# Another order of work in the opening and in the last attention iterations of a two-attention, two-feed-forward kernel

### Which function is being tuned?

```python
x = x + attn_a(layernorm(x))   # 16 sequences of 2048 x 1024, 16 heads of 64, rope on q and k, softmax, @ Wo.T
x = x + ffn(layernorm(x))      # one of 8 experts per sequence: gelu(x @ W1 + b1) @ W2 + b2, then @ Wo, 0.3 x, residual
x = x + attn_b(layernorm(x))   # causal linear attention in buckets of 64
x = x + ffn(layernorm(x))
```

### What was edited?

Five things. (1) GpSimd computes the deviation of tile 15 inside q's first rope, between its two products, and issues the second weight load after tile 10's deviation. (2) v's third block is no longer projected before the first scores; it is the filler of step 0, and q's blocks stand in steps 2, 9 and 16. (3) The ropes of k's third and fourth blocks are done by VectorE. (4) Three output products of the first sequence leave iterations 11 to 13 and stand in steps 1 to 11 of iteration 15; the four "f" flips stand in steps 4, 8, 14 and 16 in the order 2, 3, 0, 1, and tiles 2 and 3 are loaded in iteration 13; x tiles 4 to 6 of the feed-forward part are loaded between the last stores of output tiles. (5) The projections of iterations 1 to 5 and 11 to 14 have other step sizes.

```diff
         if it > 0:
-            put_unit(1, ("tr", it - 1, 1), 8)
+            put_unit(1 if it < 15 else 12, ("tr", it - 1, 1), 8)
         put_unit(17, ("tr", it, 0), 8)
         if it == 0:
-            put_unit(0, ("v", 0, 3), 8)
-            for g_, w in ((1, 1), (2, 2), (3, 15)):
+            for g_ in (2, 3):
+                put_unit(g_ - 2, ("v", 0, g_), 8)
+            for g_, w in ((1, 2), (2, 9), (3, 16)):
                 put_unit(w, ("q", 0, g_), 8)
-            project((3, 9, 18, 24), (4, 4), (4, 4), (4, 4))
+            project((3, 10, 18), (4, 4), (4, 4), (4, 4))
+            for a, w, sizes in (("k", 24, (3, 3, 2)), ("v", 27, (4, 4)), ("q", 29, (3, 3, 2))):
+                put_unit(w, (a, j, 3), *sizes)
         elif it < 6 or it == 14:
-            project((2, 9, 18, 25), (3, 3, 2), (4, 4), (4, 4))
+            for g_, w, long in ((0, 2, "kq"), (1, 10, "v" if it < 14 else ""), (2, 18, "kq"), (3, 26, "")):
+                for a in "kvq":
+                    w = put_unit(w, (a, j, g_), *((3, 3, 2) if a in long else (4, 4)))
...
         elif it < 14:
-            project((2, 9, 18, 25), (4, 4), (4, 4), (4, 4))
+            project((2, 9, 18), (4, 4), (4, 4), (4, 4))
+            for a, w in zip("kvq", (25, 27, 29) if it < 11 else (25, 28, 30)):
+                put_unit(w, (a, j, 3), *((4, 4) if w > 25 or it < 11 else (3, 3, 2)))
         else:
-            for k, w in enumerate((11, 13, 15, 16)):
+            for u, w in ((29, 1), (30, 5), (31, 9)):
+                put_unit(w, ("o", 0, u), 3, 3, 2)
+            for k, w in ((2, 4), (3, 8), (0, 14), (1, 16)):
                 put_unit(w, ("f", k), 8)
...
-    spare += [(it, w) for it in range(9, 14) for w in (0, 8, 15, 16, 24, 31) if (it, w) != (10, 16)]
+    spare += [(it, w) for it in range(9, 14) for w in (0, 8, 15, 16, 24, 31)
+              if (it, w) != (10, 16) and (it < 11 or w < 31)]
...
+    DVE_ROPED = [("k", 0, 2), ("k", 0, 3)]
...
-        if it == 15 and 6 <= w < 10:
+        if it == 14 and w in (8, 24):
+            return [(1, 2 + w // 24)]
+        if it == 15 and w in (6, 7):
             return [(1, w - 6)]
...
         for tt in range(13):
             pool_rstd(g, (n, 0, tt))
+            if tt == 10:
+                load_h(g, 1)
...
-        pool_rope(g, ("q", 0, 0))
-        pool_rstd(g, (n, 0, 15))
-        load_h(g, 1)
-        for g_ in range(1, NG):
-            pool_rope(g, ("k", 0, g_))
+        pool_rope(g, ("q", 0, 0), tile=(n, 0, 15))
+        pool_rope(g, ("k", 0, 1))
...
+            if (it, w % 32) in ((13, 4), (13, 12)):
+                k = (4, 12).index(w % 32) + 2
+                if k == 2:
+                    sy.wait_ge(sm["rdv"], V("rdv", (1, 0, "idx")))
+                stored(sy, (0, 0, k))
+                load_x(sy, 1, (1, k), f"ld{k + 4}", F_[1].xt[:, k, :], 0, k)
             if (it, w % 32) == (15, 1):
                 sy.wait_ge(sm["pv"], V("pv", 15 * NTL - 1))
-                for k in range(4):
+                for k in range(2):
...
         for u in range(15, 32, 2):
             sp_out_end(sy, 1, u)
+            if u > 25:
+                k = u // 2 - 9
+                stored(sy, (0, 1, k + 8))
+                load_x(sy, 1, (1, k), f_ld(k), F_[1].xt[:, k, :], 0, k)
...
-        for k in range(0 if n == 3 else 4, 8):
+        for k in range(0 if n == 3 else 7, 8):
...
-        first(("v", 0, 2))
         first(("k", 0, 3), 12, 13, 14, 15)
...
+    def dve_rope(v, unit):
+        i, sl = ROPED.index(unit), slice(unit[2] * 512, (unit[2] + 1) * 512)
+        roped(v, ROPED[i - 2])
+        v.tensor_tensor(rt1[:, i % 2, :], raw[i % 3][:], cos_t[:, sl], ALU.mult).then_inc(sm["rpd"], N("rpd"))
+        v.wait_ge(sm[f"sw{i % 3}"], V(f"sw{i % 3}", unit))
+        v.tensor_tensor(rt2[:, i % 2, :], rsw[i % 3][:], sin_t[:, sl], ALU.mult).then_inc(sm["rpd"], N("rpd"))
+        v.wait_ge(sm["rpd"], last("rpd"))
+        v.tensor_tensor(k_h[0][:, sl], rt1[:, i % 2, :], rt2[:, i % 2, :], ALU.add).then_inc(sm["rpd"], N("rpd", unit))
...
-        dve_unit(v, ("v", 0, 2))
         dve_unit(v, ("k", 0, 3))
+        for unit in DVE_ROPED:
+            dve_rope(v, unit)
```

More of the change, by code:

```diff
@@ L58 @@
     "rope",
+    "rpd",
     "fmm",
@@ L397, in emit @@
             SPARE[at], u = ("o", 0, u), u + 1
-    assert u == 32
+    assert u == 29
     PLAN = [plan(it) for it in range(NIT)]
@@ L405, in emit @@
             [("o", 1, 31)]]
-    FIRST = [("k", 0, 0), ("v", 0, 0), ("q", 0, 0), ("k", 0, 1), ("v", 0, 1), ("k", 0, 2), ("v", 0, 2), ("k", 0, 3)]
+    FIRST = [("k", 0, 0), ("v", 0, 0), ("q", 0, 0), ("k", 0, 1), ("v", 0, 1), ("k", 0, 2), ("k", 0, 3)]
     UNITS = FIRST + [PLAN[it][w][0] for it in range(NIT) for w in range(32) if w in PLAN[it] and PLAN[it][w][2] == 8
@@ L410, in emit, with roped @@
     PLACE_OF = {u: i for i, u in enumerate(UNITS)}
+    DVE_ROPED = [("k", 0, 2), ("k", 0, 3)]
+    def roped(e, unit):
+        sem = "rpd" if unit in DVE_ROPED else "rope"
+        e.wait_ge(sm[sem], V(sem, unit))
     def unit_bank(unit):
@@ L438, in ln_apply_at @@
             return [(0, 1, w // 4)]
-        if it == 15 and w == 9:
-            return [(1, 0)]
+        if it == 15 and w == 1:
+            return [(1, 2)]
         unit = ended(it * 32 + w) or (None,)
@@ L443, in ln_apply_at @@
             return [(0, 1, unit[1] + 2)]
-        return [(1, unit[1] + 1)] if unit[0] == "f" and unit[1] < 3 else []
+        return [(1, (unit[1] + 1) % 4)] if unit[0] == "f" and unit[1] != 1 else []
     def fillers(n):
@@ L518, in load_h, with pool_rope @@
             g.dma_start(w_h[p][:, i, :, :], src).then_inc(sm[f"h{nm}{p}"], N(f"h{nm}{p}", j, 16))
-    def pool_rope(g, unit):
+    def pool_rope(g, unit, tile=None):
         kind, j, g_ = unit
@@ L526, in pool_rope @@
         g.wait_ge(sm["fev"], V("fev", unit))
+        if i > 1 and ROPED[i - 2] in DVE_ROPED:
+            roped(g, ROPED[i - 2])
         g.tensor_tensor(rt1[:, i % 2, :], raw[i % 3][:], cos_t[:, sl], ALU.mult).then_inc(sm["rop"], N("rop"))
+        if tile is not None:
+            pool_rstd(g, tile)
         g.wait_ge(sm[f"sw{i % 3}"], V(f"sw{i % 3}", unit))
@@ L796, in sp_attn_a @@
                 load_router(sy, 1, 0)
-            if (it, w % 32) == (14, 24):
-                for i in range(4):
+            if (it, w % 32) in ((14, 24), (15, 14)):
+                for i in range(2) if it == 14 else range(2, 4):
                     stored(sy, (0, 0, o_tile(0, 24 + 2 * i)))
                     load_o(sy, 1, i)
+            if (it, w % 32) in ((13, 4), (13, 12)):
[4 more added lines that the diff above has]
+                load_x(sy, 1, (1, k), f"ld{k + 4}", F_[1].xt[:, k, :], 0, k)
             if (it, w % 32) == (15, 1):
                 sy.wait_ge(sm["pv"], V("pv", 15 * NTL - 1))
-                for k in range(4):
+                for k in range(2):
                     stored(sy, (0, 0, k))
@@ L982, in pe_scores @@
         if G == 0 and m % 2 == 0:
-            t.wait_ge(sm["rope"], V("rope", ("k", it, m // 2)))
+            roped(t, ("k", it, m // 2))
         if G % 2 == 0 and m == 0:
-            t.wait_ge(sm["rope"], V("rope", ("q", it, G // 2)))
+            roped(t, ("q", it, G // 2))
         for kl in range(2):
@@ L1089, in pe_hidden @@
             elif G == 0:
-                t.wait_ge(sm["fev"], V("fev", ("f", 3)))
+                t.wait_ge(sm["fev"], V("fev", ("f", 1)))
             else:
@@ L1350, in dve_unit @@
             if i >= 3:
-                v.wait_ge(sm["rope"], V("rope", ROPED[i - 3]))
+                roped(v, ROPED[i - 3])
             hp = j % NP
```

### What did one profiled run look like?

One profiled execution on the slowest core, in us unless ns is written; L12 is line 12 of the kernel. 1 busy time (PEld: TensorE's weight loads), 2 busy tenths in 40 slices (PEclk: granted clock), 3 DMA queues, 4 the chain that ended last, 5 costly groups with the idle time before them and its releaser, 6 DMA issues.

```text
span 2869.9 us, 69218 instructions; the slowest of 8 cores (2850.1 to 2869.9 us)
## 1 busy us (share of the span) xinstructions
PE 2790.5 (97%) x25922; PEld 1520.5 (53%) x25922; DVE 1014.1 (35%) x1874; ACT 1630.3 (57%) x1900; POOL 1028.9 (36%) x1127
## 2 busy tenths in 40 slices
PE   5999999999999999999999999999999999999999
PEld 3666666666666665444444444555555544444444
DVE  5222225422222223322222214666666522222222
ACT  6999999988888896122232223455554522222222
POOL 6544446544444343032252213233324322232221
PEclk9999999999999999999999999999999999999999
DMA  6231123222122248533455115222215361443110
GB/s 153 45 60 31 45 67 89 55 62 65 48 76 77 57 113 184 160 83 89 104 109 112 59 52 132 72 77 74 67 60 127 73 147 56 113 91 96 59 59 37
DMA packets 106239, 239.21 MB, mean 83 GB/s; under 512 B 21888, under 2 KB 42432, under 8 KB 105920
## 3 DMA queue, kind: packets, MB, share of 16 engines
q1 hardware_dynamic: 77392, 173.65, 18.6%
q0 software_dynamic: 28528, 61.14, 14.0%
HBM read 211.92 MB, written 67.11 MB: 97 GB/s over the span
## 4 chain that ended last, share of the span: by engine, by line
PE 92%; DMA 2%; ACT 2%; DVE 2%; issue 2%; POOL 0%; SPq 0%; DVEq 0%; ACTq 0%; POOLq 0%
PE wide L1098 15%; PE wide L1120 15%; PE bank L1010 10%; PE wide L990 9%; PE wide L1151 8%; PE wide L1172 8%; PE bank L956 7%; PE bank L1274 4%; PE bank L967 4%; PE bank L960 4%; PE bank L1172 4%; DMA f_xt<-xs 2%; PE wide L1203 1%; PE wide L882 1%; PE bank L882 1%
## 5 line engine op out<-in xcount | busy, mean ns | idle before, releaser
L1687 ACT ACTIVATE e_sb<-wide 128x1024 bf16<-128x1024 f32 x1024 | 975.3, 1041 | 98.0 <-PE wide L990 76.5
L1120 PE MATMUL wide<-h_sb,w2s 128*128 128x512 bf16 x2048 | 456.7, 381 | 6.0 <-ACT rs_sb L1722 6.0
L1695 ACT ACTIVATE h_sb<-wide,b1f 128x512 bf16<-128x512 f32 x256 | 176.3, 689 | 479.7 <-PE wide L1098 479.5
L1098 PE MATMUL wide<-f_xnT,w1s 128*128 128x512 bf16 x2048 | 447.7, 379 | 0.1
L1010 PE MATMUL bank<-v_h,e_sb 128*128 128x65 bf16 x8192 | 348.3, 194 | 9.7 <-DVE on L1337 5.4
L1010 PEld LDWEIGHTS bank<-v_h,e_sb 128*128 128x128 bf16 x8192 | 285.9, 98 | 119.2 <-issue 118.6
L990 PE MATMUL wide<-q_h,k_h 64*128 64x256 bf16 x4096 | 323.2, 273 | 14.8 <-ACT e_sb L1687 11.4
L1098 PEld LDWEIGHTS wide<-f_xnT,w1s 128*128 128x128 bf16 x2048 | 200.0, 98 | 240.9 <-issue 0.6
L1120 PEld LDWEIGHTS wide<-h_sb,w2s 128*128 128x128 bf16 x2048 | 199.7, 99 | 239.1 <-issue 11.6
L529 POOL TENSOR_TENSOR rt<-rsw,sin_t 128x512 bf16<-128x512 bf16 x128 | 147.6, 1153 | 355.1 <-DMA rsw<-raw 355.1
L1722 ACT ACTIVATE rs_sb<-wide,b2f 128x512 bf16<-128x512 f32 x128 | 87.9, 689 | 323.9 <-PE wide L1120 320.8
(11 more groups left out here) (258 smaller groups left out, 3353.6 us busy)
## 6 DMA issues: line engine op xcount, KB each, us to landing
f_xt<-xs SPq DMA_DIRECT2D x64, 512.0 KB, 4.6
x_res<-xin SPq DMA_DIRECT2D x44, 512.0 KB, 4.9
rsw<-raw SPq DMA_DIRECT2D x512, 32.0 KB, 1.9
xs<-x_res SPq DMA_DIRECT2D x32, 512.0 KB, 3.2
xs<-f_xt SPq DMA_DIRECT2D x32, 512.0 KB, 5.1
b_xt<-xs SPq DMA_DIRECT2D x32, 512.0 KB, 3.3
xs<-b_xt SPq DMA_DIRECT2D x32, 512.0 KB, 2.6
yout<-f_xt SPq DMA_DIRECT2D x32, 512.0 KB, 4.7
```

The source lines that it names most:

```text
L1098: ins = t.matmul(half[fc % 2], f.w1[s][:, c, fc * 128:(fc + 1) * 128], f.xnT[G % 2][:, c, :], start=(c == 0), stop=(c == NCH - 1))
L1120: ins = t.matmul(half[2 + jc % 2], f.w2[s][fc // 8][:, fc % 8, jc * 128:(jc + 1) * 128], f.h[:, fc, :], start=(fc == 0), stop=(fc == NFC - 1))
L1687: a.activation(e_sb[i % NE][:], wide[i % 3][:].rearrange("p a b -> p (a b)"), AF.Exp, scale=INV_SCALE_A).then_inc(sm["ex"], N("ex", i))
L1695: a.activation(F_[n].h[:, fc, :], half[fc % 2], AF.Gelu, bias=b1f[:, s, fc:fc + 1]).then_inc(sm["hev"], N("hev", (n, G, fc)))
```

### How fast was the old version?

| what | value |
|---|---|
| median of 3 runs | 2875.82 us (lowest 2875.21) |
| profiled execution, its own time | 2872.0 us |
| its span, slowest core | 2869.9 us |
| spans of the 8 cores | 2850.1 to 2869.9 us |
| granted clock of the cores | 0.995 to 0.998 |
| busy: TensorE, ScalarE, VectorE, GpSimd | 97%, 57%, 35%, 36% |
| chain that ended last: TensorE, DMA, ScalarE, VectorE, issue | 92%, 2%, 2%, 2%, 2% |

### What was predicted before the run?

TensorE, busy 97% of the span, was taken to bound the kernel. Terms of 3 + 4.5 + 2 + 6 + 1 = 16.5 us were cut to 15 us less: 2861 us, 8 in 10 between 2848 and 2874.

### Faster or slower?

Run time stayed within half a per cent, down by 0.33%.

The changed kernel takes 0.9967 of the time of the kernel before, 95% interval 0.9956 to 0.9977; of 2878.93 us that is 9.5 us less (6.6 to 12.7). The medians of nine runs each are 2867.47 and 2878.93 us. Some executions of either kernel fell in a slower state of the chip; medians and highest values contain them, ratios do not, and where few of the others are left a ratio has a wide interval or is missing. The profiled execution took 2865.56 us, its slowest core 2863.9 us; the cores' spans run from 2845.2 to 2863.9 us, with a granted clock of 0.994 to 0.998.

The account below looks back on a forecast made before the run.

Parts of the forecast that it names:

- Products out of iterations 11 to 13: Iterations 11 to 13: three output products at 1.73 us each leave steps bound by TensorE, 5.2 us.
- The same products nearly free in iteration 15: Iteration 15: the products go, in thirds, into steps where TensorE has work for 7.46 of 10 us; 4.5 us counted net.
- Less slow clock in iteration 15: After the light steps: loads spread over iteration 13 remove most of the slow clock (2.9 us lost); 2 us counted.
- The opening: Before the first scores: last deviation about 3.3 us earlier, v's third block out of the way some 2 more; net 3 us.
- The strongest way to the other side: Early weight load takes bandwidth from opening's x tiles, VectorE's wait blocks evictions, iteration 15's loads come late: 2882 us.
- the fillers' cost: Opening: v's third block as filler in a TensorE-bound step, about -1 us, and the next filler held back about 1 us.
- VectorE holding back a filler: Opening: VectorE, waiting for the swapped rows of its second rope, should hold the next filler back by about 1 us.
- The start of the feed-forward part: First feed-forward part: TensorE's idle time and slow clock come from waiting for x tiles, now loaded earlier; 6 of 8.2 us.
- The evened sizes: Projection steps: evening them may give 1 us.
- a reserve of 1.5 us: Whole kernel: the sum of 16.5 us was lowered to 15 us, as some of it will meet the next wait.

### Why the prediction came out right in sum and wrong in its parts

The forecast was 15 us less, in a range of 2 to 28; measured were 9.5 us less. The main cause of the gain is that full steps were relieved: iterations 11 to 13 gave 5.3 us for three output products taken out, and iterations 1 to 5 gave 4.0 us for evened step sizes, mean of the cores. Of these 9.3 us, 5.5 were given back, 2.9 in iteration 15 and 2.6 in the opening with iteration 0.

- **Products out of iterations 11 to 13 (5.2 us forecast): right.** 211.3 us became 206.0, and 211.3 again with the three products put back. Those steps are bound by TensorE (ScalarE idles 24.2 of the 211.3 us), so a product of 1.73 us is worth its own time.
- **The same products nearly free in iteration 15 (0.7 us of cost forecast): wrong.** They cost 3.8 us: with them put back iteration 15 took 75.0 us instead of 78.8 (iteration 14 took 1.8 us more in that run, so over both it is 2.0). The idle share of TensorE there was read as room. Part of it was: TensorE's waits for exponentials fell from 4.9 us to 1.2. But its stops without a releaser (nothing that the program waits for ended them), 1 to 3 us at a time, grew from 1.6 us to 3.3. They come while the DMA engines are full (share 1.00 to 1.06): with six transfers of 256 KB (pieces of W2, the second feed-forward weight) moved out of these steps, iteration 15 took 74.7 us with the products in it, and the stops fell to 1.0. A step with slack can absorb part of such a stop, a filled one cannot; the last is the reading of these runs and was not measured by itself.
- **Less slow clock in iteration 15 (2 us forecast): wrong.** In the profiles the granted clock fell to 0.5 (1.2 GHz) between about 1068 and 1100 us on five cores before and on five after; TensorE was idle 2 to 3 of 10 us around it. With the six transfers moved out, one core of eight still showed it. The new order of flips and loads by itself gave at most 0.9 us (75.9 before, 75.0 with the products put back), which is within the 1 us by which untouched stages differ between profiles.
- **The opening (3 us forecast): wrong in sign.** The last deviation was moved ahead inside q's rope, but what comes before it slipped: the weight load, now issued after tile 10's deviation, ran beside the swapped rows of k's first rope (the block with its rows exchanged, which small transfers write for the rope's second product), and that rope went on at 45.99 us instead of 42.78. The deviations of tiles 13 to 15 follow it on GpSimd, TensorE idled 2.84 us for the next tile, and its clock fell to half over k's third block (3.19 us instead of 1.89). The strongest way to the other side that the prediction named, the early load in the way of a transfer, did happen; it hit the swapped rows and not the x tiles. With the load late again the first scores started at 57.1 us instead of 62.3, 4.4 us ahead of the kernel before, where the forecast had counted 5.3 ahead of the fillers' cost. The other part of that forecast, VectorE holding back a filler, was there as well: it waited 3.3 to 4.9 us for its rows in that run, and 3.3 us were left at the first attention norm.
- **The start of the feed-forward part (6 us forecast): 1.4 us.** The forecast took the x tiles for the wait. They did land earlier, but VectorE's list has the scaling of the output bias row ahead of their statistics, and that row was still loaded after all stores; VectorE waited 7.56 us for it. The trace of the kernel before already had this wait: 8.77 us for the row and only 1.49 behind it for the tile. The step that failed is that the tiles were taken for the only wait. With the bias row loaded with the tiles the block took 29.4 us instead of 35.2, 7.2 under the kernel before: the amount was about right (6 of 8.2), the path was not.
- **The evened sizes (1 us forecast): 4.0 us.** Undone alone, 306.2 us became 310.5. The term was mis-sized, and the forecast gave no working for it. TensorE and ScalarE are both nearly full in these iterations: ScalarE idled 6.8 of 310.2 us before and 4.5 of 306.2 after. TensorE's recorded waits for exponentials (2.4 us before, 1.9 after) and one wait of 1.1 us for an attention norm, gone after, show only part of the gain; the rest was not traced.

So the forecast's range held because it was wide (26 us), and because one underestimate and a reserve of 1.5 us stood against four optimistic terms. That the sum came near is in part luck; of the parts, the products taken out of full steps were forecast rightly.

Open stay why iteration 14 grew by 1.8 us with the products put back (six cores of eight had stops of TensorE without a releaser there, 1.4 us in the mean), and whether these stops are waits for instructions: all 18 over 0.8 us in the changed kernel end 2.2 to 2.7 us after the start of an instruction packet, but no run changed that by itself.

### What carries over to other kernels?

Before a stage's idle time is used as room for work, look at what it absorbs: steps beside full DMA engines had stops of 1 to 3 us, and three products of 1.73 us cost up to 3.8 us there until six transfers were moved. When an early transfer is meant to end a wait, follow the waiting engine's list in the trace before and find every other transfer ahead of the same instruction; one bias row was worth 5.8 us. And a bulk load moved ahead can be paid by the small transfers beside it that stand on the path: here 3.2 us at one rope.

### What did the runs show of the hardware?

- The swapped rows of one rope (four transfers of 32 KB) were used at 42.08 and 42.78 us without the weight load beside them and at 45.99 with it, after a wait of 3.25 us; rows of another rope, beside the same load 10 us later, kept VectorE waiting for up to 4.88 us.
- TensorE stopped without a releaser in the program 18 times for over 0.8 us in iterations 1 to 15 of the changed kernel (eight cores), each time until 2.2 to 2.7 us after the start of a 16,384-byte packet on the queue that carries instructions. Of 730 such packets at a DMA share under 0.3 none had a stop of over 0.3 us at that place behind it, of 210 at 0.9 or more 32 had.
- A product of two 128x512 bf16 tiles takes 1.15 us on GpSimd and 0.42 us on VectorE, 2.7 times less. The Trainium skill, "GPSIMD Engine Reference", section "4. When to use GPSIMD", puts GpSimd at about half of VectorE's speed for operations of two inputs and names VectorE's faster mode among the reasons; the trace has it somewhat further apart. The rope of k's fourth block, from its eviction to its end, took 4.8 us on VectorE and 6.5 on GpSimd before; 2.3 of the 4.8 were a wait for rows.
